# Graph network on one core: tiles per bank of 8 destinations in the adjacency stage

**Profiler page.** How to read it: one execution, slowest core, us unless ns; L and a number is a source line. 1 busy time by engine, 2 the same in 40 slices (tenths; PEclk the granted TensorE clock), 3 DMA queues, 4 the chain that set the end, 5 groups by cost and what they waited for, 6 DMA issues and landing times.

```text
span 3477.5 us, 79300 instructions
## 1 busy us (share of the span) xinstructions
PE 2943.1 (85%) x19882; PEld 2145.9 (62%) x19883; DVE 2089.6 (60%) x4783; ACT 954.0 (27%) x2055; POOL 1467.2 (42%) x1572
## 2 busy tenths in 40 slices
PE   6979999999999969977777777778777788788887
PEld 4742456777777759965555555556555565555555
DVE  7999999999999954443344444344443344444334
ACT  5110234455665611122222122212122222122212
POOL 0000000000000000047777777777777777777774
PEclk7989999999999989978888888888888878888879
DMA  2000011122222259933333333333333333333332
GB/s 62 0 0 0 38 56 75 75 94 112 113 112 113 112 225 349 347 95 80 80 79 78 90 81 78 81 78 81 78 78 81 81 87 81 78 81 78 81 78 76
DMA packets 284225, 325.49 MB, mean 94 GB/s; under 512 B 233633, under 2 KB 244050, under 8 KB 271384
## 3 DMA queue, kind: packets, MB, share of 16 engines
q1 hardware_dynamic: 233688, 218.73, 19.6%
q0 software_dynamic: 50240, 104.17, 10.5%
HBM read 237.68 MB, written 85.09 MB: 93 GB/s over the span
## 4 chain that ended last, share of the span: by engine, by line
POOL 41%; PE 36%; issue 16%; DVE 5%; DVEq 1%; POOLq 1%; DMA 0%; ACT 0%; SPq 0%; ACTq 0%
POOL shared L545 41%; PE pb L1385 9%; PE pa L1385 9%; PE pc L1379 6%; PE pd L1379 5%; PE pd L1343 3%; PE pf L1345 1%; DVE shared L1022 1%; PE pb L1470 1%; DVE loop L1022 1%; DVEq L1022 0%; PE pa L1463 0%; PE pb L1597 0%; PE pb L1353 0%; DVE loop L1027 0%
## 5 line engine op out<-in xcount | busy, mean ns | idle before, releaser
L545 POOL DMA_INDIRECT shared<-lin_table,idx x1539 | 1452.3, 944 | 471.1 <-issue 468.3
L1196 DVE TENSOR_TENSOR shared<-pb,shared 128x512 f32<-128x512 f32 x368 | 238.3, 687 | 1132.6 <-DMA shared<-lin_table,idx 1060.5
L574 POOL DMA_DIRECT2D lin_table<-c x12 | 9.2, 770 | 1497.4 <-issue 1307.6
L1544 PE MATMUL pb<-we_sb,shared 128*128 128x128 f32 x3136 | 611.5, 355 | 0.0
L1544 PEld LDWEIGHTS pb<-we_sb,shared 128*128 128x128 f32 x3136 | 517.9, 250 | 118.1 <-issue 117.7
L794 ACT ACTIVATE shared<-pa,be_col 128x512 f32<-128x512 f32 x392 | 247.9, 683 | 1105.7 <-PE pa L1533 1105.7
L1540 PE MATMUL pb<-be_parts,ones 3*128 3x512 bf16 x392 | 176.3, 450 | 396.8 <-DVE shared L1196 396.7
L1022 DVE TENSOR_SCALAR shared<-col_h,shared 128x784 bf16<-128x784 f16 x1092 | 403.6, 418 | 5.0 <-issue 4.3
L1540 PEld LDWEIGHTS pb<-be_parts,ones 3*128 3x128 bf16 x392 | 36.4, 93 | 460.3 <-issue 444.7
L1385 PE MATMUL pb<-shared,c 128*128 128x392 bf16 x1568 | 304.0, 329 | 1.7 <-DVE shared L1022 0.9
L1533 PE MATMUL pa<-shared,we_sb 64*128 64x512 f32 x784 | 300.8, 854 | 0.7 <-ACT shared L789 0.7
(11 more groups left out here) (235 smaller groups left out, 3815.7 us busy)
## 6 DMA issues: line engine op xcount, KB each, us to landing
adjacency<-shared SPq DMA_DIRECT2D x49, 1568.0 KB, 5.6
shared<-adjacency SPq DMA_DIRECT2D x49, 1568.0 KB, 8.8
shared<-in_edge_attr_dram SPq DMA_DIRECT2D x195, 256.0 KB
table_sb<-lin_table SPq DMA_DIRECT2D x3072, 0.5 KB
shared<-lin_table,idx POOLq DMA_INDIRECT x1539
lin_table<-c POOLq DMA_DIRECT2D x12, 256.0 KB, 7.2
out_dram<-xr SPq DMA_DIRECT2D x12, 256.0 KB
shared<-in_dst_dram SPq DMA_DIRECT2D x1, 512.0 KB
```

The source lines that it names most:

```text
L545: pool.indirect_dma_start(out=dest(s, j), out_offset=None, in_=table, in_offset=bass.IndirectOffsetOnAxis(ap=idx[:, s, j:j + 1], axis=0)). ...
L1196: dve.tensor_tensor(msgs[s % 2][:, h, :, :], pb[:, h, :].rearrange("p (i f) -> p i f", f=F), rows[:, h, :, :], ALU.mult).then_inc(msg_read ...
L1544: last = pe.matmul(pb[:, h, i * F:(i + 1) * F], act_t[:, h, i * P:(i + 1) * P], we2_sb[:, :], start=False, stop=(i == 3))
```

**Starting point.**

- median of 3 runs: 3481.03 us
- profiled execution, its own time: 3479.19 us
- its span in the profile: 3477.5 us
- busy: TensorE matmul (PE): 2943.1 us, 85% of the span
- busy: weight load (PEld): 2145.9 us, 62%
- busy: VectorE (DVE): 2089.6 us, 60%
- busy: ScalarE (ACT): 954.0 us, 27%
- busy: GpSimd (POOL): 1467.2 us, 42%

**Task.**

```python
dst = jnp.minimum((6250 * uniform(...) ** 2.0).astype(int32), 49999)   # sorted; src follows
def gcn_conv(x, edge_index, W, b):
    h = x @ W                                    # with self loops added to src, dst
    deg = segment_sum(ones, dst); dinv = rsqrt(deg)
    return segment_sum(h[src] * (dinv[src] * dinv[dst])[:, None], dst) + b

h = relu(layernorm(x));  x = x + gcn_conv(relu(gcn_conv(h, W1, b1)), W2, b2)
h = relu(layernorm(x))
m = (silu(edge_attr @ We1 + be1) @ We2 + be2) * (h[src] @ Wlin)
out = x + h + silu(segment_sum(m, dst) @ Wn1 + bn1) @ Wn2 + bn2
```

**Modification.** Each bank of 8 destinations ("half", 392 columns) gets its own range of tiles, its own column and source one-hots and one matmul for a tile. The head has 4 tiles in blocks 0 to 8, 3 in blocks 9 to 28 and 2 in blocks 29 to 48. Further tiles come in pairs, by a count that VectorE computes at the start, in a `While` loop (by fours in blocks 0 to 8). The last head tile comes after the loop. The table of ranges has 784 entries, so the tests at the start compare 784 columns and use two banks. The copies to SBUF stay one for each 16 destinations.

```diff
+SEGMENTS = ((0, 9, 4), (9, 29, 3), (29, NB, 2))
-TESTS = 8
+TESTS = 5
...
-            step(dve.tensor_scalar(um_i[:, :, :], um_i[:, :, :], 4, None, ALU.arith_shift_right))
+            step(dve.tensor_scalar(um_i[:, :, :], um_i[:, :, :], 3, None, ALU.arith_shift_right))
...
-                    dve.tensor_scalar(tests[i % TESTS][0:rows, :], col_h[0:rows, 0:NW], unit_cols[0:rows, i:i + 1], None,
+                    dve.tensor_scalar(tests[i % TESTS][0:rows, :], col_h[0:rows, 0:NH], unit_cols[0:rows, i:i + 1], None,
...
+            pair_counts = windows[:, 0:2 * NB, 1, :]
+            step(dve.tensor_tensor(pair_counts, pair_counts, windows[:, 0:2 * NB, 0, :], ALU.subtract))
+            step(dve.tensor_scalar(pair_counts, pair_counts, 0, 1, ALU.max, ALU.add))
+            dve.tensor_scalar(pair_counts, pair_counts, 1, None, ALU.arith_shift_right).then_inc(windows_ready, 1)
...
-                return dve.tensor_scalar(to, col_h[:, :], keys[i][:, ahead:KC][:, bass.ds(tile, 1)], float(-WC * w),
+                return dve.tensor_scalar(to, col_h[:, 0:HC], keys[i][:, ahead:KC][:, bass.ds(tile, 1)], float(-HC * half),
...
-                    dve.wait_ge(head_used[1], b * WB + (w + 1))
-                    sources(head_lo[w % 2], iota_u[:, :, 0:HEAD], first_tile, 0, HEAD)
-                    head_columns(0)
...
-                    with dve.If_lt(spans[w], spans[WB + w]):
-                        odd_pair(dve, lead, start, spans[w], spans[WB + w])
...
-                    head_columns(1)
+                    dve.wait_ge(head_used, b * WB + (w + 1))
+                    for h in range(2):
+                        half = 2 * w + h
+                        spans = ranges[half // WB]
+                        first, more = spans[half % WB], spans[WB + half % WB]
+                        first_tile = dve.snap(first, min_val=0, max_val=UNITS - heads)
...
+                        sources(head_lo[w % 2][h][:, :, 0:n_src], iota_u[:, :, 0:n_src], first_tile, 0, n_src)
+                        for t in range(heads - 1):
+                            head_column(t)
...
+                        if heads == HEAD:
+                            dve.reg_alu(lead, more, 1, ALU.bitwise_and)
+                            dve.reg_alu(more, more, 1, ALU.arith_shift_right)
+                            with dve.If_ne(lead, 0):
+                                loop_pair(h, first_tile, heads)
+                                dve.reg_add(first, first, T)
+                            with dve.While(lambda: more):
+                                u = tile_at()
+                                loop_pair(1 - h, u, heads)
+                                loop_pair(h, u, heads + T)
...
+                        else:
+                            with dve.While(lambda: more):
+                                loop_pair(h, tile_at(), heads)
+                                dve.reg_add(first, first, T)
+                                dve.reg_add(more, more, -1)
+                        head_column(heads - 1)
...
-            def tile_counts(ps, lo, col, first=False, end=False):
-                for h in range(2):
-                    last = pe.matmul(ps[:, h, 0:WC // 2], lo, col[:, h * WC // 2:(h + 1) * WC // 2], start=first, stop=end)
-                return last
...
+                        def head_count(t):
+                            pe.wait_ge(head_hot[h], ahead_of + (w * heads + t + 1))
+                            return pe.matmul(ps, head_lo[w % 2][h][:, :, t], head_col[w % 2][h][:, t, :],
+                                             start=(t == 0), stop=(t == heads - 1))
```

More of the change, by code:

```diff
@@ L21 @@
 WC = W * NB
+HC = WC // 2
+NH = 2 * NW
+HB = 2 * WB
 CB = 7
@@ L43 @@
 HEAD = 2 * T
-TESTS = 8
+SEGMENTS = ((0, 9, 4), (9, 29, 3), (29, NB, 2))
+SPAN_BANKS = ((0, 25), (25, NB))
+TESTS = 5
 EXACT = 256
@@ L56 @@
 assert NB == CHUNKS * CB and NB == BATCHES * RB + 1 and G == ITERS * RING and 0 < FULL_TAIL < U and TAIL % P
-assert NW <= 512 and WC // 2 <= 512 and UNITS % 2 == 0 and U == 8
+assert HB * 25 <= 512 and HC <= 512 and NH <= WC and UNITS % 2 == 0 and U == 8
+assert all(b0 % 2 == 1 for b0, _, _ in SEGMENTS[1:]) and all(h <= HEAD for _, _, h in SEGMENTS)
 assert N_NODES <= PAD_DST
@@ L154, in gnn_kernel @@
         um_f = sb("um_f", [P, 2, HALVES * U], fp32)
-        tests = [part(pre, i * NW // 2, NW // 2, bf16) for i in range(TESTS)]
+        tests = [part(pre, i * NH // 2, NH // 2, bf16) for i in range(TESTS)]
         unit_cols = sb("unit_cols", [P, 2 * UCOLS], fp32)
@@ L276, in gnn_kernel @@
         head_hot = [sem(f"head_hot{i}") for i in range(2)]
-        head_used = [sem(f"head_used{i}") for i in range(2)]
+        head_used = sem("head_used")
         tile_hot = [[sem(f"tile_hot{i}_{t}") for t in range(T)] for i in range(2)]
@@ L359, in window_spans, with span_pieces, heads_ahead @@
             eng.load(regs, windows[0:1, bass.ds(b, 1), :, :].rearrange("a b m w -> a (b m w)"))
[L361 to L366, removed]
+        def span_pieces():
+            for bank, (b0, b1) in enumerate(SPAN_BANKS):
+                for s0, s1, heads in SEGMENTS:
+                    lo, hi = max(b0, s0), min(b1, s1)
+                    if lo < hi:
+                        yield bank, lo, hi, heads
+        N_SPANS = 2 * len(list(span_pieces()))
+        def heads_ahead(segment):
+            return sum((b1 - b0) * WB * heads for b0, b1, heads in SEGMENTS[0:segment])
         def bank_rows(n, k, q):
@@ L892, in _ @@
             dve.wait_ge(shared_free, 1)
-            step(dve.memset(windows[:, NB:NB + 1, :, :], 0))
+            step(dve.memset(windows[:, 2 * NB:2 * NB + 2, :, :], 0))
             for n in range(2):
@@ L1008, in _ @@
                     dve.sem_inc(tile_hot[i][t], 1)
-            ranges = [[dve.alloc_register(f"range_dve{i}_{n}") for n in range(2 * WB)] for i in range(2)]
-            lead, start = dve.alloc_register("lead_dve"), dve.alloc_register("start_dve")
-            dve.wait_ge(windows_ready, 2)
+            ranges = [[dve.alloc_register(f"range_dve{i}_{n}") for n in range(HB)] for i in range(2)]
+            lead = dve.alloc_register("lead_dve")
+            dve.wait_ge(windows_ready, N_SPANS + 1)
             for t in range(HEAD):
@@ L1029, in sources, with build_block @@
                                          ALU.is_equal)
-            def build_block(b, i, k, first=False):
-                spans = ranges[i]
+            def build_block(b, i, k, heads, ahead_of, opening=False):
                 dve.wait_ge(key_ready[i], k + 1)
                 dve.sem_inc(passed, 1)
+                n_src = 2 if heads == 2 else HEAD
                 for w in range(WB):
[L1036 to L1040, removed]
-                    dve.wait_ge(head_used[1], b * WB + (w + 1))
-                    sources(head_lo[w % 2], iota_u[:, :, 0:HEAD], first_tile, 0, HEAD)
-                    head_columns(0)
[L1045 to L1058, removed]
-                    with dve.If_lt(spans[w], spans[WB + w]):
-                        odd_pair(dve, lead, start, spans[w], spans[WB + w])
[L1062 to L1068, removed]
-                    head_columns(1)
-                    if w == WB // 2:
-                        window_spans(dve, ranges[1 - i], b + 1)
@@ L1073, in _, with head_column, loop_pair, tile_at @@
-            window_spans(dve, ranges[0], 0)
[L1074 to L1077, removed]
+                    dve.wait_ge(head_used, b * WB + (w + 1))
[4 more added lines that the diff above has]
+                        first_tile = dve.snap(first, min_val=0, max_val=UNITS - heads)
+                        def head_column(t):
+                            columns(head_col[w % 2][h][:, t, :], i, first_tile, t, half).then_inc(head_hot[h], 1)
+                        sources(head_lo[w % 2][h][:, :, 0:n_src], iota_u[:, :, 0:n_src], first_tile, 0, n_src)
+                        for t in range(heads - 1):
+                            head_column(t)
+                        if half == 0 and not opening:
+                            dve.wait_ge(head_hot[1], ahead_of)
+                            dve.sem_inc(passed, 1)
+                            for o in range(2):
+                                dve.wait_ge(tile_hot[o][T - 1], units[o])
+                            dve.sem_inc(key_used[1 - i], 1)
+                        def loop_pair(e, u, ahead):
+                            dve.reg_add(units[e], units[e], 1)
+                            dve.wait_ge(tile_used[e][0], units[e])
+                            columns(loop_col[e][:, 0, :], i, u, ahead, half)
+                            dve.wait_ge(tile_used[e][1], units[e])
+                            sources(loop_lo[e], iota_t[:, :, :], u, ahead, T).then_inc(tile_hot[e][0], 1)
+                            columns(loop_col[e][:, 1, :], i, u, ahead + 1, half).then_inc(tile_hot[e][1], 1)
+                        def tile_at():
+                            return dve.snap(first, min_val=0, max_val=UNITS - heads)
```

(97 more changed lines are left out.)

72 lines of the change are left out of this document (40 added, 32 removed).

**Estimate beforehand.** VectorE was taken to bound the adjacency stage throughout: some 970 us before, about 870 plus 60 allowed after, saving about 45; less about 8 for the span computation, net some 40, giving 3442 us, range 3395 to 3500.

**Outcome.** Change in run time: +6.7%.

The kernel became slower: 3713.98 us median (3712.82 to 3716.79), against 3480.5 us; ratio 1.0673, 95% interval 1.0661 to 1.0684. That is some 233 us more.

A forecast was written before the change was run, and what follows sets the result against it.

The forecast's parts named there:

- I allow 60 us in all: Adjacency stage: time beyond VectorE's operations (about 870 us), including a loop test in each of 784 halves, put at 60 us.
- The way to a slower end that the prediction named: Between VectorE's short operations: issue costs 0.15 us a half, nearly 120 us, with TensorE's clock falling; about 3500 us; slower 0.22.
- Its own terms: Adjacency stage: some 970 us before; after, about 870 us of VectorE operations plus 60 us allowed; saving given as about 45 us.
- The pairs: Pair loop on VectorE: some 230 half-width pairs at 0.66 us, 150 us, against 298 at about 0.87 us before.
- The narrow source comparison: VectorE's narrow head source comparisons in the adjacency stage: 320 at 0.20 us each to the next start.
- VectorE binds throughout: Adjacency stage: TensorE falls below VectorE's about 870 us, so VectorE sets the pace throughout.
- The fear of TensorE's clock: Part of the slower end: TensorE's clock falls as it idles, with issue costs giving about 3500 us; slower 0.22.
- the 45 us forecast for the whole stage: Adjacency stage: saving of about 45 us from the narrower halves, before the span computation gives back about 8.
- The start: Span computation before the histogram: tests twice as wide and more small steps give back about 8 us.

**Why the prediction was wrong.**

**The main cause.** A test of the pair loop in every half (one bank of 8 destinations) makes VectorE's sequencer, which issues its operations, as slow as the operations themselves. It then gets no lead, and what it ran hidden behind queued operations stands in the open, register loads above all. With loops in blocks 9 to 48 that never run, the kernel took 3654 us; without these loops 3516 us (both leave out the edges of 54 pairs): of the 233 us, 138 are for tests that decide nothing, 119 of them still there when the loop's body is one instruction. Between these two traces 78 us of difference lie in the halves before a register load, 39 at the borders of blocks and 25 in the other halves, all of the 25 in blocks 29 to 48 (142 in sum; the rest of the kernel took 4 us less).

**How it works, as far as the traces tell.** A test took 0.12 us in VectorE's sequencer and, at the median, 0.24 us more passed until its next instruction. Right behind a load, when little is queued, the sequencer went from half to half in 0.78 and 0.86 us with tests and in 0.42 and 0.51 without, in blocks 29 to 48, where a half's three operations take 0.76 us; in blocks 9 to 28 in 0.91 and 1.00 against 0.54 and 0.64, where they take 1.03. So in the late blocks the sequencer is the slower of the two and every half loses some 0.1 us, and in the earlier ones it is barely faster. In the changed kernel a load of 2.57 us began 0.18 us before VectorE's last queued operation ended, and VectorE stood idle for 2.65 us. Without tests four operations started during a load of 1.10 us, the second of its block, and no gap appeared. The first load of a block isn't hidden even then: the half before it took 1.6 us (blocks 9 to 28) and 1.2 us (29 to 48) more than others. The Trainium skill's page Perfetto Trace Analysis, section Sequencer Loop, says that a sequencer pushes an engine's instruction into a queue and executes a control instruction itself; the trace agrees, by the load that hides behind queued operations and the one that doesn't. The loss of lead is read from these traces; no run changed the lead alone.

**"I allow 60 us in all" was the step that failed.** The prediction took VectorE's operations by their distances, 870 us, and allowed 60 us for everything between them, so a stage of some 930 us. By the same distances and the counts that ran the operations are about 884 us (an estimate: 2,176 head columns at 0.23, 464 source comparisons at 0.33, 320 at 0.30, 203 pairs at 0.66); VectorE's part of the stage lasted 1198 us, so some 315 us stood between them. Of these 138 came with the loops of blocks 9 to 48, about 24 are what their 54 pairs cost beyond their operations, about 56 are first loads that stand open even without the loops, about 87 lie in blocks 0 to 8; some 10 are not placed. VectorE's idle time in the stage, 255 us (45 before), says the same less fully, since an operation that starts after a gap also loses its overlap with the one before it (a column operation lasts 0.32 us, with 0.23 to the next start). The register loads had no term at all: they doubled in number on VectorE and doubled in size on TensorE, and the trace before had shown 0.6 us of loss at each of VectorE's (2.31 us for a window with one, 1.68 without). The way to a slower end that the prediction named, issue costs of 0.15 us a half and some 3500 us, was the right kind and much too small: 315 us over 784 halves is 0.40 us. (Its own terms, 970 less 930 us, make a saving of 40 us in the stage, not 45; that is small beside the miss.)

**The pairs.** Taken at 0.66 us each by the operations' distances; 54 of them cost 60 us, 1.1 us each; a turn of the loop brings a second test and a jump, but no run shows that these are the difference. Their number was estimated at 230 and was 203.

**The narrow source comparison.** Taken at 0.20 us to the next start; it took 0.30, because its tiles were strided. That is 32 us of VectorE, but making it contiguous changed nothing (3714.87 us) while the tests were there, and gave 20 us once the loops of blocks 9 to 48 were gone (3495.68 against 3515.84 us): work on an engine's operations doesn't count while its issue is the limit.

**"VectorE binds throughout": right in the engine, wrong in the part of it.** Halving TensorE's loads gave 3712.84 us and 784 more matmuls 3717.58 us, so TensorE had room, as said. But what bound was VectorE's issue, not its operations. The fear of TensorE's clock was idle: the granted clock fell to 0.88 in the stretch from 1060 to 1450 us and, lifted to 0.94 there by the added matmuls, gave nothing.

**A gain was there, in one segment only.** Without the pair loops and with contiguous comparisons, blocks 29 to 48 took 248.4 us against 294.1 before. That it is near the 45 us forecast for the whole stage is chance, and the run leaves out the edges of 44 pairs there (one in the kernel before); by their operations alone, 0.66 us each, they would take 29 of the 46 us back (an estimate). Blocks 9 to 28 took 366.9 us against 338.7: halving the columns took a column operation's distance only from 0.335 to 0.23 us and doubled the number of heads. The Trainium skill's page VectorE: DVE Perf Modes, section on the TRN2 errata, says that operations reading SBUF pay a fixed extra time per instruction; the rows agree, as half the columns saved a third.

**The start** was sized right: 8 us forecast; the stage's first register load on VectorE came at 257.8 us instead of 249.1.

**The sum.** Of the 233 us, 60 are the 54 pairs of blocks 9 to 48, 138 the loops around them, and 36 what is left without both: 9 at the start, about 22 in blocks 0 to 8, 28 in blocks 9 to 28, less 25 in blocks 29 to 48. Blocks 0 to 8, whose loops have two tests, were not tried apart.

**What to carry to other kernels.**

Before splitting work into shorter operations with control flow between them, count what the engine's sequencer must do for each piece, tests and register loads included, and compare it with the operations' time; where the two come close, the queue has no lead left and everything that it hid comes into the open. Test it by giving the engine's sequencer a little more or less to do: with two register operations more for each piece the kernel took 67 us longer here, although 65 us of loads went with them, while a shorter operation gave nothing. When a load or a wait is sought in a trace, sort by its place in the program: with a lead its gap appears later than the load itself. A stretch in which no engine is busy to the end, with gaps marked "issue" or with waits on an engine that has itself been waiting, is what this looks like.

**What the runs showed of the hardware.**

- A load of registers from SBUF took about 0.6 us for 8 words, 1.1 for 16 and 2.1 for 32 at the median. In the changed kernel VectorE's second load of a block took 1.1 us in all 49 blocks, the first 2.0 us on the mean in blocks 9 to 48 (1.1 to 2.6), and without the pair loops 3.06 in blocks 9 to 28; why was not found.
- A loop that is never entered, on VectorE and TensorE together, cost 119 us / 640 = 0.19 us for each half with a body of one instruction, 138 / 640 = 0.22 with one of about a dozen, what it uncovered included.
- VectorE's sequencer took 0.36 us more from half to half with such a test than without (0.78 against 0.42 us, right behind a load).
- A 128x256 bf16 comparison took 285 ns on contiguous tiles and 383 ns on strided ones.
